# Attention in a decoder block: one division per tile through narrow products, and one copy of the values

### What is the reference?

```python
x = x + _L0_attn_ref(_layernorm(x), ...)
x = x + _L0_xattn_ref(_layernorm(x), ctx_2048, Wq, bq, Wk, bk, Wv, bv, Wo, bo)
x = x + _L0_ffn_ref(_layernorm(x), w_gating, w_linear)

# _L0_xattn_ref, with x and c of shape (16, 64, 256)
q, k, v = _proj(Wq, bq, x), _proj(Wk, bk, c), _proj(Wv, bv, c)   # einsum('oc,bct->bot') + bias
q, k, v = (a.reshape(b, 8, 8, 256).transpose(0, 1, 3, 2) for a in (q, k, v))
q, k = _rope(q, 4), _rope(k, 4)
scores = jnp.einsum('bhqd,bhkd->bhqk', q, k) / jnp.sqrt(8.)
p_attn = jax.nn.softmax(scores, axis=-1)
out = jnp.einsum('bhqk,bhkd->bhqd', p_attn, v)
out = out.transpose(0, 1, 3, 2).reshape(b, 64, 256)
return _proj(Wo, bo, out)
```

### What was edited?

`divide` on TensorE and VectorE now treats both sequences of a tile at once, in the middle of the next tile's step; the call at the end of the step is gone. Instead of four transposes of 128 x 128 per sequence it makes eight products per tile with the copied tile as weights and 36 columns of the identity (9 of each 32) as the moving side, so that bank 7 receives only the 8 rows of output and the sum of each head. VectorE makes one reciprocal of 32 elements and one product of 256 elements per tile instead of two of each. `values` on ScalarE is one copy of 128x256 instead of two of 128x128, with the two index levels of `vst` swapped. ScalarE's wait before it overwrites `oS` follows the new count.

```diff
@@ setup
-        rec = sb("rec", [P, 16])
+        rec = sb("rec", [P, 32])
-        vst = [dtt[:, 2 * i:2 * i + 2].rearrange("p b (k h d) -> p b k h d", k=2, h=HEADS) for i in range(2)]
+        vst = [dtt[:, 2 * i:2 * i + 2].rearrange("p k (b h d) -> p k b h d", b=2, h=HEADS) for i in range(2)]
@@ ScalarE
-                v = ps[:, 7, :].rearrange("p (k c h d) -> p k c h d", k=4, c=2, h=HEADS)
-                for b in range(2):
-                    last = act.activation(vst[slot][:, b, :, :, 0:HD], v[:, 0:2, b], ACT.Copy)
-                last.then_inc(v_read, 1)
+                act.activation(vst[slot].rearrange("p k b h d -> p (k b h) d")[:, :, 0:HD],
+                               ps[:, 7, 0:D].rearrange("p (n d) -> p n d", d=HD), ACT.Copy).then_inc(v_read, 1)
             def weighted(j, b):
                 act.wait_ge(pv_ok, 4 * j + 2 * b + 2)
                 if not (isinstance(j, int) and j < 1):
-                    act.wait_ge(nm_full, 2 * (j - 1) + b + 1)
+                    act.wait_ge(nm_full, j)
                 act.activation(oS[b], ps[:, 6, :], ACT.Copy).then_inc(o_read, 1)
@@ VectorE
-            def divide(j, b):
-                dve.wait_ge(nm_full, 2 * j + b + 1)
-                w = ps[:, 7, :].rearrange("p (n h r) -> p n h r", n=4, h=GRP)
-                dve.reciprocal(rec[:].rearrange("p (n h) -> p n h", n=4), w[:, :, :, HD]).then_inc(nm_rec, 1)
-                dve.wait_ge(nm_rec, 2 * j + b + 1)
-                if b == 0 and not (isinstance(j, int) and j < 1):
+            def divide(j):
+                dve.wait_ge(nm_full, j + 1)
+                w = ps[:, 7, 0:8 * GRP * (HD + 1)].rearrange("p (n r) -> p n r", r=HD + 1)
+                dve.reciprocal(rec[:], w[:, :, HD]).then_inc(nm_rec, 1)
+                dve.wait_ge(nm_rec, j + 1)
+                if j:
                     dve.wait_ge(at_full, j)
-                dve.tensor_tensor(att.rearrange("p q (b c) -> p (q b) c", b=2)[:, :, 32 * b:32 * b + 32].rearrange(
-                    "p n (h d) -> p n h d", h=GRP), w[:, :, :, 0:HD],
-                                  rec[:].rearrange("p (n h a) -> p n h a", n=4, a=1).to_broadcast([P, 4, GRP, HD]),
+                dve.tensor_tensor(att.rearrange("p q (n d) -> p (q n) d", d=HD), w[:, :, 0:HD],
+                                  rec[:].rearrange("p (n a) -> p n a", a=1).to_broadcast([P, 32, HD]),
                                   ALU.mult).then_inc(nm_read, 1)
@@ VectorE, step
                 if not first:
-                    divide(j - 1, 1)
+                    divide(j - 1)
...
-                divide(j, 0)
@@ TensorE
-                                     vst[slot][:, hg, k, GRP * b + g, :],
+                                     vst[slot][:, k, hg, GRP * b + g, :],
...
-            def divide(j, b):
-                take(nm_read, 2 * j + b + 1)
-                pe.wait_ge(o_read, 2 * j + b + 1)
-                for q in range(2):
-                    for hg in range(HG):
-                        n = 2 * q + hg
-                        last = pe.transpose(ps[:, 7, n * P:(n + 1) * P], oS[b][:, hg * D + q * P:hg * D + (q + 1) * P],
-                                            identf[:])
+            def divide(j):
+                take(nm_read, j + 1)
+                pe.wait_ge(o_read, 2 * j + 2)
+                pick = identf[:].rearrange("p (g r) -> p g r", g=GRP)[:, :, 0:HD + 1]
+                for o in range(2):
+                    for q in range(2):
+                        for b in range(2):
+                            n = (4 * q + 2 * b + o) * GRP * (HD + 1)
+                            last = pe.matmul(ps[:, 7, n:n + GRP * (HD + 1)], oS[o][:, b * D + q * P:b * D + (q + 1) * P],
+                                             pick, start=True, stop=True)
                 last.then_inc(nm_full, 1)
             def back(j):
                 take(at_read, j + 1)
-                pe.wait_ge(nm_read, 2 * j + 2)
+                pe.wait_ge(nm_read, j + 1)
@@ behind the steps, on VectorE and TensorE
-            divide(NT - 1, 1)
+            divide(NT - 1)
```

More of the change, by code:

```diff
@@ L1205, in step @@
                 first = isinstance(j, int) and j == 0
-                def more(u, pair):
-                    if last > 1:
-                        maxima(j + 1, u, pair)
                 if last > 3:
@@ L1213, in step @@
                     dve.wait_ge(n_st, j + 4)
-                more(0, 0)
-                more(0, 1)
+                if last > 1:
+                    maxima(j + 1, 0, 0)
+                if last > 1:
+                    maxima(j + 1, 0, 1)
                 if last > 3:
                     moments(j + 3)
-                more(1, 0)
+                if last > 1:
+                    maxima(j + 1, 1, 0)
                 if not first:
-                    divide(j - 1, 1)
-                more(1, 1)
+                    divide(j - 1)
+                if last > 1:
+                    maxima(j + 1, 1, 1)
                 if last == 1:
                     variances(*FSPAN[0])
-                more(2, 0)
-                more(2, 1)
-                more(3, 0)
+                if last > 1:
+                    maxima(j + 1, 2, 0)
+                if last > 1:
+                    maxima(j + 1, 2, 1)
+                if last > 1:
+                    maxima(j + 1, 3, 0)
                 if last > 3:
@@ L1230, in step @@
                     residual(j - 1)
-                more(3, 1)
-                divide(j, 0)
+                if last > 1:
+                    maxima(j + 1, 3, 1)
             step(0, 0)
@@ L1717, in step @@
                     project_qk(i, c + 3)
-                divide(j, 0)
             step(0, 0)
             for i in range(2):
-                bank7[0] = (nm_read, 4 * i + 1)
                 step(i, 1)
                 step(i, 2)
-            bank7[0] = (nm_read, 9)
             step(2, 1, 3)
```

### What did one profiled run look like?

How to read it: one execution, slowest core, us unless ns; L and a number is a source line. 1 busy time by engine, 2 the same in 40 slices (tenths; PEclk the granted TensorE clock), 3 DMA queues, 4 the chain that set the end, 5 groups by cost and what they waited for, 6 DMA issues and landing times. The chain is left out here.

```text
span 295.9 us, 5848 instructions
## 1 busy us (share of the span) xinstructions
PE 228.9 (77%) x2090; PEld 122.8 (41%) x2090; DVE 232.0 (78%) x470; ACT 197.7 (67%) x291; POOL 103.6 (35%) x150
## 2 busy tenths in 40 slices
PE   0197467896576856648939999999999989978994
PEld 0153234543345434334222344444444343337993
DVE  4949986988798999985747698989898889445653
ACT  2549035459898997844117698888888878873562
POOL 6972991000050001274644080817263920020000
PEclk9997959999997999775555799999999999999999
DMA  7950000029004100001110111111111110000111
GB/s 224 400 184 1 0 0 2 1 70 355 0 3 144 54 0 20 0 4 47 27 50 20 38 59 39 54 46 54 44 53 44 45 37 21 3 0 2 35 55 53
DMA packets 14899, 16.96 MB, mean 57 GB/s; under 512 B 2569, under 2 KB 12953, under 8 KB 14873
## 3 DMA queue, kind: packets, MB, share of 16 engines
q1 hardware_dynamic: 14872, 16.62, 17.3%
HBM read 10.17 MB, written 1.05 MB: 38 GB/s over the span
## 5 line engine op out<-in xcount | busy, mean ns | idle before, releaser
L1159 DVE TENSOR_REDUCE mx<-ps 128x2 f16<-128x512 f32 x128 | 82.2, 686 | 13.4 <-PE ps L1584 11.5
L1584 PE MATMUL ps<-xpp 32*128 32x256 f16 x256 | 43.3, 302 | 4.5 <-DVE mx L1159 3.2
L768 ACT ACTIVATE xc<-ps 128x1024 f32<-128x1024 f32 x32 | 32.6, 1019 | 11.7 <-PE ps L1615 11.6
L479 POOL TENSOR_TENSOR taps<-taps,ropet 128x512 f32<-128x512 f32 x16 | 21.0, 1315 | 52.9 <-ACT taps L659 52.9
L1615 PE MATMUL ps<-xpp 32*128 32x256 f16 x256 | 27.2, 288 | 4.7 <-DMA xpp<-xpp 4.6
L1338 PE MATMUL ps<-W,xq 128*128 128x512 bf16 x96 | 23.9, 392 | 4.4 <-DVE dtt L977 2.8
L1632 PE MATMUL ps<-xc,dtt 128*32 128x256 f32 x256 | 22.2, 421 | 1.0 <-ACT cc L774 0.6
L1584 PEld LDWEIGHTS ps<-xpp 32*128 32x128 f16 x256 | 12.4, 95 | 19.3 <-DVE mx L1159 16.8
L768 ACT ACTIVATE pp<-ps 128x1024 f32<-128x1024 f32 x16 | 16.3, 1025 | 4.4 <-PE ps L1615 4.4
L768 ACT ACTIVATE al<-ps 128x1024 f32<-128x1024 f32 x16 | 16.2, 1014 | 3.0 <-PE ps L1615 2.8
L1270 DVE TENSOR_TENSOR uu<-ps,uu 128x1024 fp8e4<-128x1024 f32 x8 | 9.8, 1224 | 9.3 <-ACT uu L835 6.6
(11 more groups left out here) (173 smaller groups left out, 568.5 us busy)
## 6 DMA issues: line engine op xcount, KB each, us to landing
xpp<-xpp SPq DMA_DIRECT2D x96, 32.0 KB, 1.9
W<-w_x SPq DMA_DIRECT2D x1, 2048.0 KB, 12.3
W<-w_gate SPq DMA_DIRECT2D x1, 2048.0 KB, 7.6
X<-x_in SPq DMA_DIRECT2D x2, 512.0 KB, 4.5
W<-w_dt SPq DMA_DIRECT2D x1, 1024.0 KB, 7.7
W<-w_lin SPq DMA_DIRECT2D x1, 1024.0 KB, 10.1
X<-ctx_in SPq DMA_DIRECT2D x1, 1024.0 KB, 5.5
taps<-X SPq DMA_DIRECT2D x8, 128.0 KB, 2.0
```

The source lines that it names most:

```text
L479: pool.tensor_tensor(tqk[:, n], tqk[:, n], ropet[:], ALU.mult).then_inc(qk_add[n], 1)
L768: act.activation(pt[2 * u + q], ps[:, p:p + 2, :], ACT.Exp).then_inc(e_ok, 1)
L1159: dve.tensor_reduce(mx[b][:, hg, :, 2 * pair + e], ps[:, e, :].rearrange("p (q k) -> p q k", q=2), AX, ALU.max, negate=True).then_inc(s_re ...
L1584: yield pe.matmul(ps[:, g % 2, q * D:(q + 1) * D], qst[slot][head, b, hg, q * P:(q + 1) * P], kst[slot][head, b, hg, :], start=True, stop= ...
```

### How long did it take before?

| | |
|---|---|
| time, median of 3 runs | 298.02 us (296.79 to 299.91) |
| the profiled execution, own time | 297.73 us |
| its span | 295.9 us |
| TensorE busy | 228.9 us (77%), 2090 matmuls |
| TensorE weight loads | 122.8 us (41%) |
| VectorE busy | 232.0 us (78%) |
| ScalarE busy | 197.7 us (67%) |
| GpSimd busy | 103.6 us (35%) |

### Faster or slower?

Change in run time: +4.4%.

The changed kernel takes 310.52 us (median of 4, 310.19 to 316.41) against 297.85 us before: ratio 1.0438, interval 1.0362 to 1.0514. Timed again in a later series, it took 309.13 us (median of 4, 307.05 to 316.87) against 297.94 us, ratio 1.0349 (1.0286 to 1.0411). Executions more than 1.5% above the fastest of the same kernel, such as that of 316.41 us, are left out of the ratios. The first profile of it is of that execution of 316.41 us, and the second of one of 308.52 us; single tiles are read from both. In the first the lines that answer to those before are these.

The account below looks back on a forecast made before the run. TensorE and VectorE, alternating as limit in the attention over eight tiles, were to gain about 0.6 us over seven tiles, 4.2 us. Less 0.5 us behind the last tile, net 3.7 us: 294.3 us, between 290.5 and 298.3.

Parts of the forecast that it names:

- The price of eight products: Middle division of a tile: eight float32 products take 1.1 to 1.4 us, 0.45 to 0.75 us more than the four transposes.
- VectorE's wait in the middle: Middle of a tile's step: VectorE may wait 0.4 us, subtracted from its gain per tile.
- 36 columns leave the load as the limit: Middle division: loading 128x128 float32 weights, not the 36 columns, bounds the eight products' time.
- The gain from the removed division: End of step: transposes (0.66 us), hand-over and VectorE's 0.77 us wait vanish; net about 0.6 us a tile over seven tiles.
- VectorE's saving: Per tile: one reciprocal and one product of 256 elements, estimated at 0.43 us, save 0.4 us of VectorE work.
- The transposes back: After the middle division: they already waited 0.41 us for the product and come perhaps 0.15 us later.
- The price at the end: Behind the last tile: the whole division replaces half of one (0.60 us of transposes) and costs 0.5 us back.
- The way to the slower side: Mid-step: eight products at nearly 0.3 us each, 2.4 us; tile 0.4 us longer, 301.3 us; over 1% slower: chance 0.10.
- the sum: Attention tiles: VectorE gains about 0.75 us, TensorE 0.3 to 0.4 us a tile; alternating as limit, about 0.6 us.

### Why was the prediction wrong?

The prediction said 294.3 us, 3.7 us faster; the kernel became 11 to 13 us slower. The main cause is the form of the new products. In these kernels a float32 transpose of a 128 x 128 block is one load and one matmul (64 transposes, 64 rows); an ordinary float32 product with the same weights is two of each (64 products, 128 rows). Eight products per tile became 16 passes in one uninterrupted block of 2.0 us in the middle of the step, and in that time TensorE made nothing for the other two engines: VectorE stood 1.89 and ScalarE 1.69 us, against none and 0.33 us before. The proof is in two runs. With only the four transposes of each old division made into ordinary products, nothing merged and nothing narrowed, the kernel took 304.85 us against 298.23. With the changed kernel's products in float16, one pass each, it took 296.88 us.

Point by point:

- **The price of eight products was put at 1.1 to 1.4 us; it was 2.0.** This step failed first. The price was worked out from a row "x4" of the values' products, 0.71 us, taken for four products. The code of `values` issues two products per tile, and the source line's summary in the kernel before has 32 rows for 16 products over the eight tiles:

```profile
L1569 PE MATMUL ps<-attw,xmw x32: 275/275/582, 154.8 to 253.1; 128*128 128x128 f32 x32
...
198.98 0.52 PEld L1569 LDWEIGHTS ps<-attw,xmw 128*128 128x128 f32 x4 [0.41 <-issue]
```

The row was four passes of two products. Its loads last 0.19 us each and 0.52 us together, so one starts every 0.11 us; an estimate from that for 16 passes, the last matmul with its 0.28 us, is 1.9 us. The Trainium skill's page "TensorE: Matmul & The Clock Gate" (Terms) says that on trn2 the loads and matmuls have a transposing mode that is 4 times faster for float32. The traces agree with the direction but show less here: four transposes 0.66 us, four ordinary products 1.16 us, a factor of 1.8. Against the two old groups of four transposes, 1.32 us, the eight products cost half as much again, and they cost it in one piece. VectorE's wait in the middle was put at 0.4 us and was 1.89.

- **"36 columns leave the load as the limit" was right.** Products of 36 columns took 1.98 us a block and those of 64 took 2.00 us. The 16 loads took 1.86 us in both, and the eight loads of four products with 128 columns 0.97 us, so a load starts every 0.11 us at all three widths. For that reason the narrowing bought next to nothing.

- **The gain from the removed division was put at 0.6 us a tile; in the inner tiles it is near zero.** The prediction counted the 0.66 us of transposes, their hand-over and VectorE's wait of 0.77 us at the end of the step as time that would vanish. The run with float16 products, where the middle block costs only 0.37 us, shows what was there to gain: four inner tiles took 55.4 us against 55.6 before, and the whole kernel became 1.35 us faster (296.88 against 298.23 us). TensorE went on earlier and then stood 0.96 us for the transfer of the maxima, where it had stood 0.19 us. The old division lay in the shadow of that transfer. VectorE's wait of 0.77 us for the transposes turned into one of 0.92 us for scores in the same place.

- **VectorE's saving was nearly right in size and worth nothing.** Reciprocal and product take 0.36 + 0.42 us instead of twice 0.26 + 0.29, so 0.32 us less a tile, against 0.4 predicted; the reciprocal of 32 elements had been left at the 0.26 us of one with 16. The transposes back waited about 0.55 us in the undisturbed tiles instead of 0.41, as forecast.

- **The price at the end was put at 0.5 us; it was 1.4.** The last stretch, up to the division of the last tile, took 10.9 us with 36 and with 64 columns at the full clock, against 9.5 before. With two divisions of ordinary products it took 10.5 us. So 1.0 us of the 1.4 is again the second pass, and the rest comes with the one block.

- **The way to the slower side was the right one, mis-sized.** It named products one after another, 2.4 us in the middle, while scores and exponentials wait, and put the time at 301.3 us. The block was 2.0 us, but an inner tile became 1.0 us longer and not 0.4, since the assumed gain beside it did not exist.

- **The clock was not in the sum.** The granted clock fell to half at three of the eight blocks in each of two profiles of the changed kernel, in the block or right behind it. With 64 instead of 36 columns in each of the eight products it fell at none of them in one profile, with blocks as long, and the time was 306.47 us. The loss can be laid out by runs: 6.6 us come with ordinary products in place of transposes (304.85 against 298.23 us), 1.6 us with their merging into one block (306.47 us), and the remaining 2.7 to 4 us with the 36 columns (309.13 and 310.52 us). The last two steps are smaller than what these few runs can size: the interval of the 64-column kernel overlaps with that of the one with ordinary products and with that of the changed kernel's second timing, and the changed kernel was timed in other series than the 64-column one and scatters from 307 to 317 us. What in the block makes the clock fall stays open. In the two float16 variants (products of 36 columns, transposes of 128) the clock fell once near 240 us, behind 1.5 to 2.6 us without work on TensorE. The Trainium skill's page "TensorE: Matmul & The Clock Gate" (Part 1) describes the clock as set by how busy the array has recently been. The falls behind the idle stretches agree with that; at the 36-column blocks the profile has TensorE busy throughout, and no run shows that the same reason holds there.

The one copy of the values, alone, measured 298.02 against 297.94 us: no effect, as assumed.

### What carries over to other kernels?

Count the passes of a product by its rows against its calls before pricing it: here a float32 transpose was one row and an ordinary float32 product with the identity two, so replacing eight transposes (1.32 us in two groups) by eight "cheaper" narrow products made them 1.98 us in one block. Before counting removed work as gained time, ask what the engine would wait for next: here a transfer came 0.8 us later in any case. A block on the engine that feeds the others makes them stand for nearly its whole length (1.89 and 1.69 us of 1.98), while a short group at a place where something is awaited anyway can be free.

### What did the runs show of the hardware?

In a row of float32 passes with 128 x 128 weights at full clock a load starts every 0.11 us, with 36, 64 or 128 columns behind it. In float16 eight products of 36 columns took 0.37 us and eight transposes of 128 columns 0.62 us; the two differ in columns and in form, and no run separates these. TensorE's granted clock can fall to half (1.2 GHz) while the profile shows the engine busy all the time. Two stretches behind blocks of 36-column products, the first in the second profile of the changed kernel, the other over 8 us in its first profile (length; busy us by engine; granted clock; DMA):

```profile
208.00:210.00 2.00, 2.00 (x22) 0.64 (x18) 1.20 (x3) 1.20 (x3) 0.53 (x1) 0.50 0.07 18
...
192.00:200.00 8.00, 8.00 (x75) 2.85 (x74) 4.97 (x9) 4.83 (x7) 2.26 (x4) 0.51 0.14 42
```

In the second, TensorE was busy for 8.00 of 8.00 us at a granted clock of 0.51, and the tile took 17.78 us instead of 15.
